# The last stage's sums kept in a ring of six PSUM banks, by node tile

## The diff under test

- The coefficient products (line 942) use two banks, 6 and 7, in place of six.
- Banks 0 to 5 become a ring: node tile i owns bank i modulo 6. TensorE first clears the six banks with products of zeros, and then adds every edge tile's product into the bank of its node tile, at an address loaded into a register from a table. The products start without a wait for the last coefficients.
- ScalarE loads the node tiles of eight edge tiles into registers and waits, ahead of each scaling, until the bank of that node tile is free.
- VectorE adds a bank to the node tile's rows once all products of that tile are done (a count from a table), and clears the bank for a later tile.
- The statistics and the normalising are done in three parts, on VectorE alone: node tiles 0 to 9, 10 to 14, and 15. The inverse root of the first two parts is computed by VectorE from a first guess in the number's bits and four Newton steps; that of the last tile by ScalarE and a reciprocal. Rows are normalised in place and stored in order.

The diff, without the declarations of the two new tables:

```diff
@@ -355,12 +357,12 @@
         row_in = [sem(f"row_in{u}") for u in range(FREE_X1 // 2 + NT // 4)]
         fin_ps = sem("fin_ps")
         added = sem("added")
-        o_nb, o_norm, o_last = sem("o_nb"), sem("o_norm"), sem("o_last")
+        bank_free, o_norm = sem("bank_free"), sem("o_norm")
         out_dma = sem("out_dma")
 
         credits = ([(s, 2) for s in (hi_done, norm_done)]
                    + [(z1_sb, 4), (qk_sb, 2), (x1T_sb, 2),
-                      (P_free, NP_BUF)]
+                      (P_free, NP_BUF), (fin_ps, 1), (bank_free, RING * KW)]
                    + [(s, 16) for s in qk_dma + x1_dma])
         CHUNKS = SP_ // CH
         FILL = (1, 1, 1, 1)
@@ -513,12 +515,10 @@
                     sp.wait_ge(ax_ps, 4 * NB)
                 sp.dma_start(xs[:, 4 * q:4 * q + 4, :], x1_view[:, 4 * q:4 * q + 4, :]).then_inc(x1_back, 16)
 
-            for i in (0, 1, 2, 3, 4, 9, 5, 10, 11, 6, 12, 7, 13, 14, 8, 15):
-                if i < 9:
-                    sp.wait_ge(o_norm, i + 1)
-                else:
-                    sp.wait_ge(o_last, i - 8)
-                sp.dma_start(a["out"][i * P:(i + 1) * P, :], xs[:, i, :]).then_inc(out_dma, 16)
+            for i in range(NT):
+                sp.wait_ge(o_norm, i + 1)
+                sp.dma_start(a["out"][i * P:(i + 1) * P, :].rearrange("p (a c) -> p a c", a=4), r_tile(r_place(i))
+                             ).then_inc(out_dma, 16)
             sp.wait_ge(out_dma, 16 * NT)
 
         @block.gpsimd
@@ -607,7 +607,7 @@
                 if FREE_X1 <= t < XR:
                     pool.wait_ge(added, t - FREE_X1 + 1)
                 if t >= XR:
-                    pool.wait_ge(fin_ps, t - XR + 1)
+                    pool.wait_ge(fin_ps, t - XR + 2)
                 nc.gpsimd.indirect_dma_start(
                     out=x_rows[t % XR], out_offset=None, in_=x1_dram,
                     in_offset=bass.IndirectOffsetOnAxis(ap=srt[:, t, 1:2], axis=0)).then_inc(row_in[landing(t % XR)[0]], 16)
@@ -931,28 +931,47 @@
             last.then_inc(stat_pe, 1)
 
             pe.wait_ge(ax_ev, 4 * NB)
-            pe.wait_ge(stat_dve, 4)
+            zeros = zero[:, :].bitcast(BF16)
+            for b in (0, 1, 2, 3, 5, 4):
+                if b == 4:
+                    pe.wait_ge(stat_dve, 4)
+                mm(ps[:, b, :], zeros[:, 0:P], zeros.unsqueeze(1).broadcast_to([P, 2, 2 * P]), start=True, stop=False,
+                   skip_group_check=True)
             for c in range(CHUNKS):
                 ks = ks_next
+                g = c // 2
+                if c % 2 == 0 and g >= 2:
+                    pe.wait_ge(v_ready, g - 1)
                 for k in range(min(CH, ST - c * CH)):
                     if k == 3 and c < CHUNKS - 1:
                         ks_next = node_tiles(c + 1)
                     t = c * CH + k
-                    g = t // 16
-                    last = mm(ps[:, g if g < 4 else g + 2, (t % 16) * KW:(t % 16) * KW + 27], ObT[:, t, :],
+                    last = mm(ps[:, 6 + g % 2, (t % 16) * KW:(t % 16) * KW + 27], ObT[:, t, :],
                               T27[:, ds(ks[k], 27)], start=(t % 16 == 0), stop=True, skip_group_check=True)
                 if c % 2:
                     last.then_inc(stat_pe, 1)
 
-            pe.wait_ge(v_ready, CHUNKS // 2)
-            for t in range(ST):
-                pe.wait_ge(W_ready, t + 1)
-                place, rows = landing(t % XR)
-                if place != landing((t - 1) % XR)[0]:
-                    pe.wait_ge(row_in[place], 16 * (rows * (t // XR) + min(rows, ST - t)))
-                if t >= 8:
-                    pe.wait_ge(added, NT + t - 7)
-                mm(ps[:, t % 8, :], W[t % WR], x_rows[t % XR], start=True, stop=True).then_inc(fin_ps, 1)
+            def node_banks(c):
+
+                _, vals = nc.values_load_multi_w_load_instructions(
+                    bank_off[0:1, c * CH:(c + 1) * CH], engines=[mybir.EngineType.PE], min_val=0, max_val=(RING - 1) * BLK,
+                    skip_runtime_bounds_check_because="the table holds one of the ring of banks")
+                return vals
+
+            banks = ps[:, :, :].rearrange("p b n -> p (b n)")
+            offs_next = node_banks(0)
+            for c in range(CHUNKS):
+                offs = offs_next
+                for k in range(min(CH, ST - c * CH)):
+                    if k == 3 and c < CHUNKS - 1:
+                        offs_next = node_banks(c + 1)
+                    t = c * CH + k
+                    pe.wait_ge(W_ready, t + 1)
+                    place, rows = landing(t % XR)
+                    if place != landing((t - 1) % XR)[0]:
+                        pe.wait_ge(row_in[place], 16 * (rows * (t // XR) + min(rows, ST - t)))
+                    mm(banks[:, ds(offs[k], BLK)], W[t % WR], x_rows[t % XR], start=False, stop=False,
+                       skip_group_check=True).then_inc(fin_ps, 1)
 
         @block.scalar
         def _(act):
@@ -1224,22 +1243,23 @@
             act.wait_ge(ax_ev, 4 * NB)
             for i in range(NT):
                 fn(r_tile(r_place(i)), r_tile(r_place(i)), ACT.Copy, scale=c_col[:, i:i + 1]).then_inc(r_scaled, 1)
-            for t in range(ST):
-                if t % 16 == 0:
-                    act.wait_ge(v_ready, t // 16 + 1)
-                if t >= WR:
-                    act.wait_ge(fin_ps, t - WR + 1)
-                fn(W[t % WR], Ob[:, t, :], ACT.Copy, scale=v_e[:, t:t + 1]).then_inc(W_ready, 1)
-
-            for g in range(2):
-                part = slice(8 * g, 8 * g + 8)
-                act.wait_ge(var_ready, NT + 8 * g + 8)
-                fn(rstd[:, part], var[:, part, 1], ACT.Sqrt, bias=cst[:, 0:1]).then_inc(dev_ready, 1)
-                act.wait_ge(rstd_ready, g + 3)
-                act.wait_ge(o_nb, g + 1)
-                for i in (range(0, 5), range(5, 9))[g]:
-                    fn(rows4(xs[:, i, :]), r_tile(r_place(i)), ACT.Identity, scale=rstd[:, i:i + 1],
-                       bias=n_col[:, i:i + 1]).then_inc(o_norm, 1)
+            act.wait_ge(sort_step, 4)
+            for c in range(CHUNKS):
+                _, tiles_of = nc.values_load_multi_w_load_instructions(
+                    k_off[0:1, c * CH:(c + 1) * CH], engines=[mybir.EngineType.Activation], min_val=0, max_val=KW * (NT - 1),
+                    skip_runtime_bounds_check_because="the table is clamped to the last node tile")
+                if c % 2 == 0:
+                    act.wait_ge(v_ready, c // 2 + 1)
+                for k in range(min(CH, ST - c * CH)):
+                    t = c * CH + k
+                    act.wait_ge(bank_free, (tiles_of[k] & (KW * NT - 1)) + KW)
+                    if t >= WR:
+                        act.wait_ge(fin_ps, t - WR + 2)
+                    fn(W[t % WR], Ob[:, t, :], ACT.Copy, scale=v_e[:, t:t + 1]).then_inc(W_ready, 1)
+
+            fn(dterm[:, 32:33], cst[:, 0:1], ACT.Sqrt)
+            act.wait_ge(var_ready, 2 * NT)
+            fn(rstd[:, NT - 1:NT], var[:, NT - 1:NT, 1], ACT.Sqrt, bias=cst[:, 0:1]).then_inc(dev_ready, 1)
 
         @block.vector
         def _(dve):
@@ -1574,11 +1594,11 @@
             own_step(v.tensor_reduce(kt_f, k_ge, AX.X, ALU.add))
             own_step(v.tensor_scalar(kt_f, kt_f, float(NT - 1), None, ALU.min))
             own_step(v.tensor_scalar(k_off[:, :], kt_f, float(KW), None, ALU.mult))
-            own_step(v.tensor_copy(kq_i, kt_f))
-            own_step(v.tensor_scalar(kq_i, kq_i, 2, None, ALU.logical_shift_right))
-            own_step(v.tensor_copy(kq_f, kq_i))
-            own_step(v.tensor_scalar(kq_f, kq_f, -float(4 * 2048 - P), None, ALU.mult))
-            v.scalar_tensor_tensor(out=r_off[:, :], in0=kt_f, scalar=2048.0, in1=kq_f, op0=ALU.mult,
+            own_step(v.tensor_scalar(kq_f, kt_f, float(RING), -float(RING * BLK), ALU.is_ge, ALU.mult))
+            own_step(v.tensor_scalar(kq2_f, kt_f, float(2 * RING), -float(RING * BLK), ALU.is_ge, ALU.mult))
+            own_step(v.tensor_tensor(kq_f, kq_f, kq2_f, ALU.add))
+            own_step(v.tensor_scalar(t_end[:, :], tend, float(ST), 1.0, ALU.min, ALU.add))
+            v.scalar_tensor_tensor(out=bank_off[:, :], in0=kt_f, scalar=float(BLK), in1=kq_f, op0=ALU.mult,
                                    op1=ALU.add).then_inc(sort_step, 1)
 
             dve.wait_ge(sort_step, 4)
@@ -1647,7 +1667,7 @@
                 dve.wait_ge(stat_pe, 3 + g + 1)
                 if g >= 2:
                     dve.wait_ge(v_ready, g - 1)
-                got = ps[:, g if g < 4 else g + 2, :].rearrange("p (t c) -> p t c", c=KW)[:, 0:n_t, 0:27]
+                got = ps[:, 6 + g % 2, :].rearrange("p (t c) -> p t c", c=KW)[:, 0:n_t, 0:27]
                 own_step(v.tensor_tensor(
                     g_prod[g % 2][:, 0:n_t * 27].rearrange("p (t s h) -> p t s h", s=3, h=9),
                     got.rearrange("p t (s h) -> p t s h", s=3),
@@ -1658,51 +1678,71 @@
                     residual(i)
 
             dve.wait_ge(sort_step, 4)
```

(108 more changed lines are left out.)

## What the kernel has to compute

```python
# first layer: N = 2048 nodes, 512 features, 8 heads, dense adjacency, then an MLP
x = _layernorm(x + _L0_gnn_ref(x, adj, ...), axis=-1)

# second layer
sub = rel_pair_index[:, 0]; obj = rel_pair_index[:, 1]      # 10,000 pairs, values 0..1499
q = (x[sub] @ Wq.T + bq).reshape(-1, 8, 64)
k = (x[obj] @ Wk.T + bk).reshape(-1, 8, 64)
att = ((q * k).sum(-1) / np.sqrt(64)).T
scores = jnp.zeros((8, n, n)).at[:, sub, obj].set(att)
scores = jnp.where((1.0 - adj).astype(bool)[None], -jnp.inf, scores)
scores = scores.at[:, di, di].set(1e-07)
aggregator_factor = jax.nn.softmax(scores, axis=2).sum(axis=0) / 8
x = _layernorm(x + aggregator_factor @ x, axis=-1)          # the output
```

## Baseline

| what | value |
|---|---|
| median of three runs | 1160.47 us (1157.04 to 1164.07) |
| the profiled execution, its own time | 1162.41 us |
| its span in the profile | 1160.7 us |
| TensorE, busy share of the span | 93% |
| VectorE | 73% |
| GpSimd | 54% |
| ScalarE | 28% |

### Its profile

One profiled execution on the slowest core, in us unless ns is written; L12 is line 12 of the kernel. 1 busy time (PEld: TensorE's weight loads), 2 busy tenths in 40 slices (PEclk: granted clock), 3 DMA queues, 4 the chain that ended last, 5 costly groups with the idle time before them and its releaser, 6 DMA issues.

```text
span 1160.7 us, 13177 instructions
## 1 busy us (share of the span) xinstructions
PE 1074.5 (93%) x3655; PEld 504.9 (43%) x3679; DVE 850.1 (73%) x1473; ACT 323.8 (28%) x513; POOL 632.1 (54%) x581
## 2 busy tenths in 40 slices
PE   6998999999999999999998999987999998959990
PEld 3554454444444444444443444433444443534440
DVE  3844798989999999999757655567777774167776
ACT  1366651120011102000169233330210112043442
POOL 1045677787788888200037772027777777067750
PEclk9998999999999999999999999998999998968995
DMA  8655432111111111001130133237888887357753
GB/s 251 255 206 182 126 101 64 28 29 28 28 32 33 28 28 28 28 28 28 44 120 2 65 110 114 108 109 220 261 254 272 265 263 211 132 185 205 208 164 145
DMA packets 73932, 144.72 MB, mean 125 GB/s; under 512 B 27054, under 2 KB 28283, under 8 KB 71323
## 3 DMA queue, kind: packets, MB, share of 16 engines
q1 hardware_dynamic: 43898, 79.98, 20.5%
q0 software_dynamic: 29408, 63.08, 18.5%
q10 hardware_dynamic: 576, 1.05, 0.3%
HBM read 126.73 MB, written 17.33 MB: 124 GB/s over the span
## 4 chain that ended last, share of the span: by engine, by line
PE 75%; POOL 10%; DVE 7%; issue 4%; DMA 2%; ACT 1%; SPq 0%; DVEq 0%; ACTq 0%; POOLq 0%
PE ps L750 28%; PE ps L807 9%; PE ps L735 8%; PE ps L955 7%; POOL arena L586 6%; PE ps L643 5%; PE ps L830 4%; POOL arena L593 4%; PE ps L758 2%; PE ps L790 2%; PE ps L655 1%; PE ps L681 1%; PE ps L942 1%; DMA arena<-q_dram,srt 1%; DVE arena L1386 1%
## 5 line engine op out<-in xcount | busy, mean ns | idle before, releaser
L750 PE MATMUL ps<-arena 128*128 128x512 f32 x768 | 329.8, 592 | 0.0
L1401 DVE SCALAR_TENSOR_TENSOR arena<-arena,q_col,adjT 128x512 f32<-128x512 f32 x384 | 279.3, 748 | 26.4 <-PE ps L750 3.2
L750 PEld LDWEIGHTS ps<-arena 128*128 128x128 f32 x768 | 145.9, 190 | 183.7 <-issue 117.6
L571 POOL DMA_INDIRECT s_dram<-pay,addr x80 | 86.4, 1080 | 148.0 <-DVE addr L1455 123.9
L556 POOL DMA_INDIRECT t_dram<-eid,tidx x80 | 97.9, 1224 | 117.3 <-DVE tidx L1295 59.4
L830 PE MATMUL ps<-U,adjT 128*128 128x512 bf16 x492 | 152.0, 388 | 5.1 <-ACT adjT L1197 3.6
L586 POOL DMA_INDIRECT arena<-k_dram,srt x94 | 94.9, 1010 | 88.4 <-DMA k_dram<-arena 60.1
L735 PE MATMUL ps<-arena 128*128 128x512 f32 x256 | 115.3, 605 | 2.9 <-DVE arena L1386 2.9
L564 POOL DMA_INDIRECT t_got<-t_dram,tidx x80 | 104.3, 1304 | 24.4 <-issue 24.4
L807 PE MATMUL ps<-WT,arena 128*128 128x512 f32 x256 | 112.6, 593 | 1.6 <-ACT arena L1144 1.6
L559 POOL DMA_INDIRECT ef<-in_adj,fn_i x80 | 98.4, 1229 | 25.8 <-issue 25.8
(11 more groups left out here) (293 smaller groups left out, 1292.5 us busy)
## 6 DMA issues: line engine op xcount, KB each, us to landing
arena<-in_adj SPq DMA_DIRECT2D x16, 1024.0 KB, 5.1
arena<-q_dram SPq DMA_DIRECT2D x43, 256.0 KB, 3.8
arena<-r_dram SPq DMA_DIRECT2D x30, 256.0 KB, 3.2
adjT<-f_dram SPq DMA_DIRECT2D x4, 1280.0 KB, 10.5
den<-rden_dram SPq DMA_DIRECT2D x32, 128.0 KB, 2.9
U<-in_x SPq DMA_DIRECT2D x2, 2048.0 KB, 9.2
x_dram<-arena SPq DMA_DIRECT2D x16, 256.0 KB, 2.1
q_dram<-arena SPq DMA_DIRECT2D x16, 256.0 KB, 2.0
```

What stands on the lines that cost most here:

```text
L750: mm(ps[:, 2 * v + u, :], Us[u][:, j, :], Pw[j % NP_BUF], start=(j == 0), stop=(j == NT - 1)).then_inc(P_free, 1)
L1401: v.scalar_tensor_tensor(out=Pw[j % NP_BUF], in0=r_b[u], scalar=q_col[:, j, ds(hp * 2 + u, 1)], in1=adjT[:, j, ds(b * BLK, BLK)], op0=ALU.max,
```

## Expected

Products from 1048.4 end near 1131, but VectorE's finishing bounds the end: ten tiles from 1112 to 1127, five to 1139, the last to 1142, its store 3 to 4, giving 1146 us against 1160.7, range 1137 to 1156.

## Timing with the edit

New time over old: 0.986, so faster.

The kernel after takes 1144.03 us (median of four runs, 1143.37 to 1145.71), against 1160.57 us before in the same comparison: a ratio of 0.986, with a 95% interval of 0.9833 to 0.9887. The profiled execution took 1144.31 us, with a span of 1142.6 us.

The account below looks back on a forecast made before the run.

Parts of the forecast that it names:

- Removing the dependent additions, starting 1.3 us earlier: Last stage: 94 dependent additions go, leaving sixteen plus ten bank clears; products start at 1048.4, 1.3 us earlier.
- Ten node tiles complete after 70 products, near 1111: Last stage: about seven edge tiles per full node tile, so the first ten are complete after 70 products, near 1111.
- VectorE's finishing, some 30 us from 1112, sets the end: VectorE after 1112: ten tiles finished near 1127, five more by 1139, the last tile 1142, its store 3 to 4.
- Products end near 1131: TensorE's 94 products, from 1048.4 at 0.855 us each plus about 2 us of slow clock, end near 1131.
- The feared slowing by ScalarE's register waits: ScalarE's scaling over 1.15 us per tile: products last 108 us, time about 1164; slower by over 0.5% given 0.06.

## Review

### Why the time came out near the forecast, and the reasons did not

**The main cause.** The kernel is 16.5 us faster (1144.03 against 1160.57 us) because fifteen of sixteen node tiles are finished and stored beside the products, and only one behind them: what lies behind the last product fell from 27.3 us (4.9 of late additions, 22.4 of statistics, normalising and stores) to 5.9 us. With the ring of banks alone and the finishing as before, the kernel took 1160.09 us against 1160.85, no gain that can be measured. With the early finishing alone, beside 94 additions, it took 1154.85 us against 1162.13. Only both together give the whole: the ring brings 94 additions of 0.69 us down to 16, and so clears the VectorE time that the finishing needs. With the stores alone held until the last product it took 1153.46 us, 9.4 us more than the kernel after, so more than half of the gain hangs on the stores. In that figure is their lower rate: they moved some 290 GB/s in pieces of 512 bytes, where the 2 KB rows of the kernel before moved 368 to 387 in most slices.

**Removing the dependent additions, starting 1.3 us earlier.** Both came. The additions went from 94 to 16, and the wait of TensorE ahead of the first product fell from 1.92 to 0.68 us. (The first product stands 1.4 us earlier in the span, but its place differs by up to 3.7 us between the profiles of the kernels with the ring.) The additions alone earned nothing that can be measured: with the ring alone and the finishing as before, the last addition ended 1.5 us earlier than in the profile before (1136.83 against 1138.34), and the median is faster by less than the noise. As the ring of that kernel held TensorE up for 2.93 us, what the additions are worth without a stall stays open.

**Ten node tiles complete after 70 products, near 1111.** Wrong, and it is the step that failed. The forecast took 10,000 pairs on 1,500 nodes for seven edge tiles a node tile. But the reference masks a pair whose adjacency entry is not set, and the kernel keeps only the others; what is left of each of the first twelve node tiles, which hold all 1,500 nodes, fits one edge tile, and 82 of the 94 products are padding of the last. The trace shows it: TensorE ran 12 products before the last node tile's wait for a bank, and the tenth sum came at 1062, not 1111.

**VectorE's finishing, some 30 us from 1112, sets the end.** Wrong with it, in the kernel as it was run. VectorE had done fifteen tiles by 1090.7 and waited 46.08 us; the products set the end. The mechanism itself was sound: when the node tiles were given seven edge tiles each, VectorE's finishing did end last in the profiled execution, with the tenth sum at 1112.99 and the two large parts done at 1129.3 and 1141.0 (forecast 1111, 1127 and 1139). The median of that kernel was 1144.54 us, within 0.5 us of the kernel after, which comes to its time by another path; the profiled execution, at 1148.59 us, was the longest of its four.

**Products end near 1131.** Too early by 5.7 us: they ended at 1136.73. About 1 us of this is a wrong reading: the forecast spread 80.29 us of the chain over 94 products, but that piece holds 180 of the 188 matrix instructions, two to a product, and so 90 products. All 94 took 83.7 us before, which from 1048.31 gives 1132.0. The other 4.7 us it put at nothing. As each of twelve node tiles has one product of 0.86 us, while VectorE needs 1.17 us to sum a node tile and clear a bank, the ring ran ahead of VectorE. The last node tile's bank had to wait for the tenth clear, and TensorE stood still for 2.67 us. In this profile its granted clock then fell again, to 0.59 and 0.55 on the mean of two windows, between its two levels of 1.00 (2.4 GHz) and 0.50 (1.2 GHz). The 82 products behind the stall took 72.32 us, against 70.66 us in two other kernels with the same ring whose clock stayed at 1.00: the fall cost some 1.7 us. The windows (busy time of TensorE, its loads, VectorE, ScalarE, GpSimd, then the granted clock, DMA share and GB/s):

```profile
1060.00:1062.00 2.00, 1.75 (x5) 0.44 (x3) 1.79 (x4) 0.24 (x1) 1.60 (x2) 1.00 0.82 242
1062.00:1064.00 2.00, 0.00 (x0) 0.00 (x0) 1.84 (x5) 0.11 (x1) 1.39 (x3) 1.00 0.77 186
1064.00:1066.00 2.00, 1.58 (x2) 0.84 (x3) 2.00 (x4) 1.59 (x6) 1.70 (x2) 0.59 0.87 231
1066.00:1068.00 2.00, 2.00 (x4) 0.78 (x3) 2.00 (x5) 1.22 (x5) 1.39 (x3) 0.55 0.73 199
1068.00:1070.00 2.00, 2.00 (x6) 0.85 (x5) 2.00 (x9) 0.93 (x3) 1.55 (x2) 1.00 0.81 246
```

With the last node tile in a bank of its own the stall was gone and the products took 83.0 us instead of 88.4.

**The feared slowing by ScalarE's register waits.** The forecast named one way to a slower kernel, near 1164 us: over 1.15 us of ScalarE for each edge tile. It did not come. Once the last node tile's products ran, ScalarE's scalings followed TensorE at 0.859 us each with 0.46 us of idle time between them. Only from 1055.14 to 1059.84 did they stand about 1.17 us apart, and then behind VectorE's bank clears.

So the forecast of 1146 us stands 2 us from the measured 1144.03 by luck, because errors cancelled: the end of the products was put 5.7 us too early, the work behind them at 15 us instead of 5.9, and the end in the span was given as the time, which is 1.7 us longer (1144.31 against a span of 1142.6 us).

### What to carry to other kernels

Moving work beside a long stage pays only where the engine that does it has room there, and where the end of the stage is not moved: test the two halves of such a change apart before one is given the credit. Count the tiles that hold data after masks and padding, not those that the input's sizes suggest: here 82 of 94 products carry padding, some 70 us of the stage at 0.859 us each. That is an estimate, and no run tested leaving them out. And a ring of buffers paced for many products a group can stall where a group has one, as here for 2.67 us.

### What was not expected of the hardware

The same 4.19 MB of output moved at 287 GB/s in pieces of 512 bytes (all stores held until the last product, 1136 to 1150 of the span, DMA engines busy for all of the time) and at 359 GB/s in rows of 2 KB (the kernel before, 1149 to 1160, busy for 96% of it), both after the gathers had ended. With the ring alone and the stores of before, rows of 2 KB moved at 359 GB/s again. The pieces and the rows come from different buffers, so their size is the likely cause and not a shown one. The Trainium skill, in "DMA: Bandwidth & Descriptors", section Specifications, names 512 bytes as the least transfer for line rate; these measurements differ, and they decide here.

After TensorE had stood still for 2.67 us, the granted clock fell to 1.2 GHz in the profile of the kernel after (mean 0.55 to 0.59 over 1064 to 1068); after 2.93 us (the ring with the finishing of before) and 2.94 us (the stores held) it stayed at 2.4 GHz. What decided in each is open. At the start of the products, too, the slow stretch was not of one length: the clock rose between 5.7 and 6.2 us, 3.1 and 3.6 us, and 3.7 and 4.2 us behind the first product in these three profiles. The Trainium skill, in "TensorE: Matmul & The Clock Gate", section "Part 1: The HAM clock gate", says that the number of matmuls that one kernel runs at the lower clock at its start differs from run to run; the three profiles agree, at the start of this stage.

Products that add into a bank at an address from a register ran at the same 0.859 us as those into a fixed bank before, and the table loads of TensorE's sequencer, which show as 0.57 us of "issue" between the short coefficient products, do not show between the long ones.
